# Staging W2 with W1 and the biases in one DMA, one register load for four experts, and rings of four quads, in a fused attention and mixture-of-experts kernel

## The chip, the cores and the metric

The kernel runs on one core of a Trainium2 chip. The metric is the device time of one execution in microseconds. The kernel before took 394.96 us (median of 3 runs, 392.66 to 395.66).

## The reference

The input x is 16 sequences of 256 tokens with 128 features, all in float32. A modulation table, six rows of 128 per sequence, comes from a small product. Then two blocks follow:

```
mod = silu(c) @ wmod                       # 6 rows of 128 per sequence
h = layernorm(x) * (1 + ca) + sa
x = x + ga * attention(h)                  # relu(q), relu(k) * decay, causal, no softmax
h = layernorm(x) * (1 + cb) + sb
w, idx = top_k(h @ Wg.T + bg, 2); w = softmax(w)
y[e] = relu(h @ W1[e].T + b1[e]) @ W2[e].T + b2[e]     # 8 experts, 128 -> 256 -> 128
x = x + gb * (sum over the two chosen experts of w * y[e])
```

## The kernel before, in words

**Groups and periods.** The 4,096 tokens are worked in 8 groups of 512 (two sequences). The program has 8 periods; period p finishes the attention of group p, begins that of group p + 1, and has five slots (`ffn(period, slot)`) into which expert work is set by the table `PLAN`. Each engine has its own written-out program in the same order of periods and slots, and each runs it strictly in order.

**Routed groups.** Groups 0 to 6 are routed, in five chunks: groups (0), (1), (2, 3), (4, 5), (6). VectorE computes for each token of a chunk two slot numbers, so that tokens of one expert lie together, padded to tiles of 128. `slots_of` also writes `tile_expert`, the expert of each tile, and raises `experts_known`. POOL then scatters the rows to the HBM buffer `h_slots` (L414, one indirect DMA per 128 rows; two buffers, used by chunks in turn). A chunk has 15 or 23 tiles, 91 in all. Four tiles make a quad (the last of a chunk has three): quads 0 to 3 are chunk 0, 4 to 7 chunk 1, 8 to 13 chunk 2, 14 to 19 chunk 3, 20 to 23 chunk 4. Group 7 is not routed: it is computed by all eight experts at the end (the dense units).

**Staging.** For each quad SP runs `stage(q)`: it waits until VectorE took the results of quad q - 3 (`y_taken`) and until the experts are known; for each tile it loads the expert number into a register (L336) and copies that expert's W1, b2 and b1 from `wall` to `wst` in SBUF (L338); then it waits for the chunk's scatters and loads the quad's rows to `xg` (L341). `store_y(q)` (L348) writes a quad's results to HBM. The rings `xg`, `wst` and `yq` have three places. Within a chunk the store of q - 2 follows the stage of q, and the last two stores of a chunk stand ahead of the first stage of the next.

**One tile (a unit).** TensorE computes the hidden layer (`hidden`, from `wst` and `xgT`), ScalarE adds b1 and applies relu (L522), and TensorE computes the output (`output`) one unit later, so its order is hidden(u), output(u - 1). W2 lies in its own buffer `w2`, and the output matmul addresses it by a register that TensorE loads from `tile_expert` (L1036). All matmuls are issued by the helper at L905, so rows are told apart by their tiles: "hidden<-xgT,wst" and "y<-w,relu". At place 1 of a quad TensorE transposes the next quad's rows (L1010), and ScalarE copies them to `xgT` (L513). At the end of a quad VectorE adds b2 into `yq` (L760); the next quad's first output waits for that.

**Gathers.** `gather(g)` on POOL (L426, eight indirect DMAs) fetches both results of each token once the last quads of its chunk are stored. It comes in POOL's order at the end of period 3 for group 0, period 4 for group 1, period 7 for groups 2 and 3, and after it for the rest. Gather 1 stands behind the 16 scatters of chunk 2 and ahead of rstd (L402) of group 5. ScalarE weighs the first result (L503, part<-yg) after the units listed in `FINALS`, VectorE adds the second and ends the group.

Of the kernel before, what the change touches and what calls it, by code (L numbers as in the profile page):

```python
# [10 lines left out]
ALU = mybir.AluOpType  # L11
# [3 lines left out]
P = 128  # L15
B, S, D = 16, 256, 128
# [18 lines left out]
Q = 4  # L35
WALL = H + D + HB
RING = 3

# [6 lines left out]
MAX_GROUPS = max(len(groups) for groups in CHUNKS)  # L45
MAX_TILES = max(TILES)
SLOTS = (MAX_TILES + Q - 1) // Q * Q * P

# [80 lines left out]
def adaln_block(nc, x, w_att, column_inputs, row_inputs, w1t, w2t, b2, wmod, out, gate_rows):  # L129
    ctx = ExitStack()  # L130
    with ctx:
# [18 lines left out]
        wall = sb("wall", [P, E, WALL])  # L150
        w2 = sb("w2", [P, E, HB, D])
        b2_rows = sb("b2_rows", [E, D])
# [19 lines left out]
        c_silu = sb("c_silu", [P, B])  # L172
        wm = sb("wm", [P, 6, D])
        r_raw = sb("r_raw", [B, 4, D])
        r_sign = sb("r_sign", [B, 2, D])
        r_abs = sb("r_abs", [B, 2, D])
        r_out = sb("r_out", [B, 4, D])
# [63 lines left out]
        scaled = sb("scaled", [P, J, D])  # L241
        acc = sb("acc", [P, J, D])

# [58 lines left out]
        @block.sync  # L302
        def _(sp):
            sp.dma_start(x_all[:, 0:J, :], x_dram[:, 0:J, :]).then_inc(in_x[0], 16)
            sp.dma_start(watt[:].rearrange("p m n -> p (m n)"), w_att).then_inc(in_watt, 16)
            sp.dma_start(x_all[:, J:2 * J, :], x_dram[:, J:2 * J, :]).then_inc(in_x[1], 16)
            sp.dma_start(wall[:, :, 0:H], w1t.rearrange("p (e h) -> p e h", e=E)).then_inc(in_w1, 16)
            sp.dma_start(b2_rows[:], b2[0:E, :]).then_inc(in_b2_rows, 16)
            sp.wait_ge(rows_ready, 3)
            sp.dma_start(mod_rows, r_out[:].rearrange("b m d -> b (m d)")).then_inc(rows_stored, 16)  # L310
            sp.wait_ge(rows_stored, 16)

            def rows_of(some, loaded):
                sp.dma_start(rows[:, some].rearrange("p b m n -> p (b m n)"),
                             mod_rows[some, :].rearrange("b n -> (b n)").partition_broadcast(P)).then_inc(loaded, 16)

            rows_of(slice(0, BG), rows_in[0])
            sp.dma_start(x_all[:, 2 * J:, :], x_dram[:, 2 * J:, :]).then_inc(in_x[2], 16)
            rows_of(slice(BG, 2 * BG), rows_in[1])
            sp.wait_ge(pool_const, 9)  # L320
            wide = zeros[:].unsqueeze(1).to_broadcast([P, SLOTS // TG, TG])
            sp.dma_start(h_slots[0].rearrange("(p a t) d -> p a (t d)", p=P, a=SLOTS // TG), wide).then_inc(cleared[0], 16)
            rows_of(slice(2 * BG, B), rows_in[2])
            sp.dma_start(w2[:].rearrange("p e h n -> p (e h n)"), w2t).then_inc(in_w2, 16)
            sp.dma_start(wall[:, :, H:H + D],
                         b2[0:E, :].rearrange("e d -> (e d)").partition_broadcast(P).rearrange(
                             "p (e d) -> p e d", e=E)).then_inc(in_b2, 16)
            sp.dma_start(h_slots[1].rearrange("(p a t) d -> p a (t d)", p=P, a=SLOTS // TG), wide).then_inc(cleared[1], 16)

            def stage(q):  # L330
                quad, r = QUADS[q], q % RING
                if q >= RING:
                    sp.wait_ge(y_taken, QUAD_OUTPUT[q - RING] + 1)
                sp.wait_ge(experts_known, quad.chunk + 1)
                for i in range(quad.size):
                    e = sp.value_load(tile_expert[0:1, quad.chunk, quad.first + i:quad.first + i + 1],  # L336
                                      min_val=0, max_val=E - 1)
                    sp.dma_start(wst[:, r, i, :], wall[:, bass.ds(e, 1), :].rearrange("p e n -> p (e n)")).then_inc(  # L338
                        w_loaded[r], 16)
                sp.wait_ge(scattered[quad.chunk], 16 * K * J * len(CHUNKS[quad.chunk]))  # L340
                sp.dma_start(xg[:, r, 0:quad.size, :],  # L341
                             h_slots[quad.chunk % 2].rearrange("(t p) d -> p t d", p=P)[:, quad.first:quad.first + quad.size, :]
                             ).then_inc(x_loaded[r], 16)

            def store_y(q):
                quad = QUADS[q]
                sp.wait_ge(y_taken, QUAD_OUTPUT[q] + 1)
                sp.dma_start(y_slots[quad.chunk].rearrange("(t p) d -> p t d", p=P)[:, quad.first:quad.first + quad.size, :],  # L348
                             yq[:, q % RING, 0:quad.size, :]).then_inc(y_stored[q % RING], 16)

            sp.wait_ge(in_w1, 16)
            sp.wait_ge(in_b2, 16)
            sp.wait_ge(b1_placed, 1)
            for c, last in enumerate(LAST_QUAD):
                first = LAST_QUAD[c - 1] + 1 if c else 0
                for q in range(first, last + 1):
                    stage(q)
                    if q >= first + 2:
                        store_y(q - 2)
                store_y(last - 1)  # L360
                store_y(last)
            sp.wait_ge(stored, 16 * (G - 1 + BG))
# [88 lines left out]
        def _(act):  # L451
# [6 lines left out]
            nc.scalar.activation(c_sig[:], c_in, ACT.Sigmoid).then_inc(c_sig_done, 1)  # L458
            nc.scalar.copy(wall[:, :, H + D:WALL], b1.rearrange("p (e h) -> p e h", e=E)).then_inc(b1_placed, 1)

# [54 lines left out]
            def relu_of(u):  # L515
                unit, before = UNITS[u], RELUS[u - 1] if u else 0
                if unit.expert is None:
                    act.wait_ge(z_mm, RELUS[u])
                    ps = hidden_ps[RING_AT["unit", u, 0] % 2]
                    staged = wst[:, unit.quad % RING, unit.place, H + D:WALL]  # L520
                    for hb in range(HB):
# [22 lines left out]
            act.wait_ge(rows_mm, 1)  # L544
            nc.scalar.copy(r_raw[:].rearrange("b m d -> b (m d)"), bank_e[0:B, :]).then_inc(rows_taken, 1)
            a_of(0)
# [30 lines left out]
        def _(dve):  # L577
# [168 lines left out]
            def start_sums():  # L746
# [3 lines left out]
                dve.wait_ge(b2_mm, 1)  # L750
                nc.vector.tensor_copy(acc[:].rearrange("p j d -> p (j d)"), bank_d[:]).then_inc(acc_step, 1)

            def take_y(u):
                unit = UNITS[u]
                dve.wait_ge(y_mm, OUTPUTS[u] + 1)
                if unit.expert is None:
                    q, size = unit.quad, QUADS[unit.quad].size
                    if q >= RING:
                        dve.wait_ge(y_stored[q % RING], 16 * (q // RING))
                    nc.vector.tensor_tensor(yq[:, q % RING, 0:size, :], y_ps[:, 0:size * D].rearrange("p (j d) -> p j d", j=size),  # L760
                                            wst[:, q % RING, 0:size, H:H + D], ALU.add).then_inc(y_taken, 1)
                    return
# [76 lines left out]
            def make_rows():  # L839
                dve.wait_ge(rows_taken, 1)  # L840
                two = r_raw[:, 0:4:3, :]
                nc.vector.tensor_scalar(r_sign[:], two, 0.0, 2.0, ALU.is_ge, ALU.mult).then_inc(rows_step, 1)
                nc.vector.scalar_tensor_tensor(out=r_abs[:], in0=two, scalar=-1.0, in1=two, op0=ALU.mult,
                                               op1=ALU.max).then_inc(rows_step, 1)
                nc.vector.tensor_copy(r_out[:, 1, :], r_raw[:, 1, :]).then_inc(rows_ready, 1)
                nc.vector.tensor_scalar_add(r_out[:, 2, :], r_raw[:, 2, :], 1.0).then_inc(rows_ready, 1)
                dve.wait_ge(rows_step, 2)
                nc.vector.tensor_scalar_max(r_abs[:], r_abs[:], G_LEAST).then_inc(rows_step, 1)
                dve.wait_ge(rows_step, 3)
                nc.vector.scalar_tensor_tensor(out=r_out[:, 0:4:3, :], in0=r_sign[:], scalar=-1.0, in1=r_abs[:],  # L850
                                               op0=ALU.add, op1=ALU.mult).then_inc(rows_ready, 1)
# [51 lines left out]
        def _(pe):  # L903
# [126 lines left out]
            def output(u):  # L1030
                unit = UNITS[u]
                pe.wait_ge(relu_done, RELUS[u])
                if unit.expert is None:
                    if unit.place == 0 and unit.quad:
                        pe.wait_ge(y_taken, QUAD_OUTPUT[unit.quad - 1] + 1)
                    e = pe.value_load(tile_expert[0:1, unit.chunk, unit.tile:unit.tile + 1], min_val=0, max_val=E - 1)  # L1036
                    for hb in range(HB):
                        last = mm(y_ps[:, unit.place * D:(unit.place + 1) * D], relu[:, u % 2, hb, 0:P],
                                  w2[:, bass.ds(e, 1), hb, :].rearrange("p e d -> p (e d)"), start=hb == 0, stop=hb == HB - 1)
                    if u in OUTPUTS:  # L1040
# [3 lines left out]
                for j in range(J):  # L1044
                    ps = bank_a if unit.expert == E - 1 and j >= JB else y_ps
                    for hb in range(HB):
                        last = mm(ps[:, j * D:(j + 1) * D], relu[:, u % 2, hb, j * P:(j + 1) * P],
                                  w2[:, unit.expert, hb, :], start=hb == 0, stop=hb == HB - 1)
                    if unit.expert == E - 1 and j % JB == JB - 1:
# [4 lines left out]
            def ffn(period, slot_no):  # L1054
                for u in units_of(period, slot_no):
                    if UNITS[u].expert is None and UNITS[u].tile == 0:
                        pe.wait_ge(experts_known, UNITS[u].chunk + 1)
                        if u == 0:
                            pe.wait_ge(in_w2, 16)
                    for q in prefetched(u):  # L1060
# [81 lines left out]
```

## Time and profile before

| | |
|---|---|
| median of the runs | 394.96 us |
| lowest, highest | 392.66, 395.66 us |
| profiled execution, its own time | 390.4 us |
| its span | 388.6 us |
| busy: TensorE matmul / weight load | 263.4 (68%) / 205.5 us |
| busy: VectorE / ScalarE / POOL | 162.9 / 137.0 / 129.2 us |
| mean granted TensorE clock | 0.831 of 2.4 GHz |
| DMA packets | 52.54 MB, mean 135 GB/s |
| q1, SP's queue | 42.28 MB, 32.6% of 16 engines |
| tiles of weights, wst<-wall | 91 DMAs of 193 KB, 2.2 us to landing |
| rows of a quad, xg<-h_slots | 19 of 256 KB (and 5 of 192), 3.1 us |

The profile is of one execution. PE is TensorE's matmuls, PEld its weight loads, DVE VectorE, ACT ScalarE, POOL GpSimd, SP SyncE; a q behind a name (SPq, PEldq) marks the engine's sequencer or queue. Times count from the span's start. In a row of the timeline the bracket gives the idle time of the engine just before the piece and what ended it; "issue" is idle time that nothing the profile shows explains.

### The profile page before, as it was taken

Reading aid. Unit: us, or ns where it says so; the run is one execution under the profiler, and the core shown is the slowest. Engines: PE = TensorE matmul, PEld = TensorE weight load, DVE = VectorE, ACT = ScalarE, POOL = GpSimd, SP = SyncE. Lnnn points to the kernel's source line nnn. Section 1 sums busy time; section 2 is a strip of 40 time slices with the busy share of each in tenths; the row PEclk is TensorE's granted clock in tenths of the full one; section 3 lists DMA queues with packets and bytes.
Section 4 is the critical chain, followed back from the end, with each engine's and each line's share of the span. In section 5 each row is a group of like instructions: output and inputs, shape, how many; then the busy total and the mean of one; then the engine's idle time right before and its main releaser. Section 6 shows DMA issues by size and latency. Waiting matters only on the chain.

```text
span 388.6 us, 5375 instructions
## 1 busy us (share of the span) xinstructions
PE 263.4 (68%) x1467; PEld 205.5 (53%) x1467; DVE 162.9 (42%) x659; ACT 137.0 (35%) x358; POOL 129.2 (33%) x150
## 2 busy tenths in 40 slices
PE   6786845888329783926577777458597605878993
PEld 4455434757328573523376546347596504755763
DVE  4748753724203445836453722540022500011755
ACT  2222323417214363222165415215424402444550
POOL 5002460451000171477610375077720047300430
PEclk9888685969857998866999989957959955899999
DMA  6599615240252322211835242265733257421121
GB/s 218 164 394 394 231 58 185 83 142 29 96 188 88 110 69 63 104 46 49 254 104 189 91 150 76 90 213 161 228 118 117 74 182 230 138 69 47 54 56 54
DMA packets 51851, 52.54 MB, mean 135 GB/s; under 512 B 4568, under 2 KB 46944, under 8 KB 51568
## 3 DMA queue, kind: packets, MB, share of 16 engines
q1 hardware_dynamic: 43424, 42.28, 32.6%
q0 software_dynamic: 3584, 7.35, 6.6%
q10 hardware_dynamic: 4816, 2.58, 2.3%
q8 instruction: 13, 0.21, 0.2%
q14 instruction: 14, 0.11, 0.1%
HBM read 19.30 MB, written 14.91 MB: 88 GB/s over the span
## 4 chain that ended last, share of the span: by engine, by line
PE 24%; issue 11%; SPq 9%; DMA 6%; DVE 6%; POOL 5%; ACT 2%; ACTq 0%; POOLq 0%; DVEq 0%
PE y L905 11%; PE hidden L905 9%; DMA xg<-h_slots 5%; SPq L338 4%; SPq L336 4%; POOL h_slots L414 4%; PE hidden L1010 2%; ACT relu L522 1%; DVE yq L760 1%; POOL yg L426 1%; DMA h_slots<-h,slot 1%; PE bank_b L905 1%; PE bank_a L905 1%; DVE acc L765 1%; DVE part L778 1%
## 5 line engine op out<-in xcount | busy, mean ns | idle before, releaser
L905 PE MATMUL y<-w,relu 128*128 (+1 forms) x484 | 83.7, 307 | 36.5 <-ACT relu L522 14.9
L905 PEld LDWEIGHTS y<-w,relu 128*128 128x128 f32 x484 | 67.9, 207 | 52.9 <-issue 52.8
L414 POOL DMA_INDIRECT h_slots<-h,slot x56 | 55.0, 982 | 86.5 <-issue 50.2
L522 ACT ACTIVATE relu<-hidden,wst 128x128 f32<-128x128 f32 x182 | 56.5, 364 | 66.1 <-PE hidden L905 64.3
L426 POOL DMA_INDIRECT yg<-y_slots,slot x56 | 54.0, 964 | 75.7 <-DMA y_slots<-yq 30.4
L905 PE MATMUL hidden<-xgT,wst 128*128 128x128 f32 x364 | 65.5, 310 | 3.6 <-issue 2.9
L905 PEld LDWEIGHTS hidden<-xgT,wst 128*128 128x128 f32 x364 | 57.1, 224 | 5.5 <-issue 4.2
L760 DVE TENSOR_TENSOR yq<-y,wst 128x512 f32<-128x512 f32 (+1 forms) x24 | 15.9, 664 | 95.6 <-PE y L905 95.6
L1010 PE MATMUL hidden<-ident,xg 128*128 128x128 f32 x91 | 18.8, 342 | 40.0 <-DMA xg<-h_slots 40.0
L513 ACT COPY xgT<-hidden 128x512 f32<-128x512 f32 (+1 forms) x24 | 13.5, 563 | 65.1 <-PE hidden L1010 65.1
L1010 PEld LDWEIGHTS hidden<-ident,xg 128*128 128x128 f32 x91 | 13.2, 175 | 42.9 <-issue 42.9
L402 POOL TENSOR_TENSOR rstd<-var_eps,half_power 128x4 f32<-128x4 f32 x8 | 8.3, 1034 | 64.3 <-DVE var_eps L585 64.3
L464 ACT ACTIVATE h<-bank_a,mod 128x256 f32<-128x256 f32 x16 | 8.1, 558 | 32.5 <-PE bank_a L916 32.5
L905 PE MATMUL bank_b<-watt,h 128*128 128x128 f32 x64 | 17.2, 354 | 0.0
L486 ACT ACTIVATE xn<-x_all,shift,rstd 128x128 f32<-128x128 f32 x32 | 13.1, 484 | 10.5 <-DVE shift L653 10.5
L529 ACT ACTIVATE relu<-hidden,column_data 128x512 f32<-128x512 f32 x16 | 11.0, 687 | 12.7 <-PE hidden L905 12.7
L905 PE MATMUL hidden<-h2T,wall 128*128 128x512 f32 x32 | 15.1, 596 | 0.0
L621 DVE TENSOR_TENSOR v<-bank_b,rows 128x256 f32<-128x256 f32 x16 | 6.0, 418 | 20.2 <-PE bank_b L905 20.2
L398 POOL TENSOR_TENSOR rstd_in<-var_in,half_power 128x4 f32<-128x4 f32 x8 | 8.2, 1026 | 17.4 <-DVE var_in L585 17.3
L596 DVE TENSOR_SCALAR xn_in<-x_all,mv_in,rstd_in 128x128 f32<-128x128 f32 x32 | 9.1, 350 | 11.1 <-POOL rstd_in L398 11.1
L905 PE MATMUL bank_b<-h,watt 128*128 128x512 f32 x16 | 12.8, 895 | 1.2 <-ACT h L464 1.2
L916 PE MATMUL bank_a<-ident,xn_in 128*128 128x128 f32 x32 | 6.5, 338 | 9.3 <-DVE xn_in L596 8.6
(140 smaller groups left out, 355.1 us busy)
## 6 DMA issues: line engine op xcount, KB each, us to landing
wst<-wall SPq DMA_DIRECT2D x91, 193.0 KB, 2.2
xg<-h_slots SPq DMA_DIRECT2D x19, 256.0 KB, 3.1
y_slots<-yq SPq DMA_DIRECT2D x19, 256.0 KB, 2.3
h_slots<-zeros SPq DMA_DIRECT2D x2, 1536.0 KB, 14.8
rows<-mod_rows SPq DMA_DIRECT2D x1, 3072.0 KB, 15.7
out_dram<-x_all ACTq DMA_DIRECT2D x7, 256.0 KB, 2.3
wall<-w1t_dram SPq DMA_DIRECT2D x1, 1024.0 KB, 9.3
rows<-mod_rows SPq DMA_DIRECT2D x2, 512.0 KB, 6.5
```

Source lines behind the costliest of these rows:

```text
L336: e = sp.value_load(tile_expert[0:1, quad.chunk, quad.first + i:quad.first + i + 1], min_val=0, max_val=E - 1)
L338: sp.dma_start(wst[:, r, i, :], wall[:, bass.ds(e, 1), :].rearrange("p e n -> p (e n)")).then_inc(w_loaded[r], 16)
L414: nc.gpsimd.indirect_dma_start(h_slots[c % 2], bass.IndirectOffsetOnAxis(ap=slot[:, g, j, k:k + 1], axis=0), h2[:, g % 4, j, :], None).the ...
L426: nc.gpsimd.indirect_dma_start(yg[:, g % 2, j, k, :], None, y_slots[c], bass.IndirectOffsetOnAxis(ap=slot[:, g, j, k:k + 1], axis=0)).then ...
L486: nc.scalar.activation(xn[:, j, :], x_all[:, g * J + j, :], ACT.Identity, scale=rstd[:, j:j + 1], bias=shift[:, j:j + 1]).then_inc(xn2, 1)
L513: nc.scalar.copy(xgT[:, q % 2, 0:size], hidden_ps[RING_AT["rows", q] % 2][:, 0:size]).then_inc(xgT_done, 1)
L522: last = nc.scalar.activation(relu[:, u % 2, hb, 0:P], ps[:, hb * P:(hb + 1) * P], ACT.Relu, bias=staged[:, hb:hb + 1])
L529: nc.scalar.activation(relu[:, u % 2, hb, :], hidden_ps[RING_AT["unit", u, hb] % 2][:], ACT.Relu, bias=b1[:, at:at + 1]).then_inc(relu_don ...
L596: nc.vector.tensor_scalar(xn_in[:, j, :], x_all[:, g * J + j, :], mv_in[:, j, 0:1], rstd_in[:, j:j + 1], ALU.subtract, ALU.mult).then_inc( ...
L760: nc.vector.tensor_tensor(yq[:, q % RING, 0:size, :], y_ps[:, 0:size * D].rearrange("p (j d) -> p j d", j=size), wst[:, q % RING, 0:size, ...
L905: return nc.tensor.matmul(dst, lhsT, rhs, start=start, stop=stop)
L1010: last = nc.tensor.transpose(ps[:, i * P:(i + 1) * P], xg[:, r, i, :], ident[:])
```

## The change

W2 loses its buffer and moves into `wall`, between W1 and b2; a tile's staging DMA now carries W1, W2, b2 and b1 (642 instead of 386 words per partition). The output matmul reads W2 from `wst` at a fixed address, and the register load and two waits on TensorE go. SP loads the experts of a quad with one call. The rings have four places, and SP's order is store(q - 4), stage(q) throughout, with four stores at the end. To make room, `acc` shares the memory of `zeros`, and `wm` and the `r_` buffers that of `yg`.

```diff
-WALL = H + D + HB
-RING = 3
+W2_AT, B2_AT, B1_AT = H, 2 * H, 2 * H + D
+WALL = B1_AT + HB
+RING = 4
...
-MAX_TILES = max(TILES)
-SLOTS = (MAX_TILES + Q - 1) // Q * Q * P
+MAX_TILES = (max(TILES) + Q - 1) // Q * Q
+SLOTS = MAX_TILES * P
...
-        w2 = sb("w2", [P, E, HB, D])
...
-        acc = sb("acc", [P, J, D])
+        acc = zeros[:].rearrange("p (j d) -> p j d", j=J)
+        early = yg[:].rearrange("p g j k d -> p (g j k) d")
+        wm = early[:, 0:6, :]
+        r_raw = early[0:B, 6:10, :]
+        r_sign, r_abs = early[0:B, 10:12, :], early[0:B, 12:14, :]
...
-            sp.dma_start(w2[:].rearrange("p e h n -> p (e h n)"), w2t).then_inc(in_w2, 16)
-            sp.dma_start(wall[:, :, H:H + D],
+            sp.dma_start(wall[:, :, W2_AT:B2_AT], w2t.rearrange("p (e h) -> p e h", e=E)).then_inc(in_w2, 16)
+            sp.dma_start(wall[:, :, B2_AT:B1_AT],
...
-                for i in range(quad.size):
-                    e = sp.value_load(tile_expert[0:1, quad.chunk, quad.first + i:quad.first + i + 1],
-                                      min_val=0, max_val=E - 1)
+                _, experts = nc.values_load_multi_w_load_instructions(
+                    tile_expert[0:1, quad.chunk, quad.first:quad.first + quad.size], engines=(mybir.EngineType.SP,),
+                    min_val=0, max_val=E - 1)
+                for i, e in enumerate(experts):
                     sp.dma_start(wst[:, r, i, :], wall[:, bass.ds(e, 1), :].rearrange("p e n -> p (e n)")).then_inc(
                         w_loaded[r], 16)
...
+            sp.wait_ge(in_w2, 16)
...
-            for c, last in enumerate(LAST_QUAD):
-                first = LAST_QUAD[c - 1] + 1 if c else 0
-                for q in range(first, last + 1):
-                    stage(q)
-                    if q >= first + 2:
-                        store_y(q - 2)
-                store_y(last - 1)
-                store_y(last)
+            for q in range(len(QUADS)):
+                if q >= RING:
+                    store_y(q - RING)
+                stage(q)
+            for q in range(len(QUADS) - RING, len(QUADS)):
+                store_y(q)
...
-                    e = pe.value_load(tile_expert[0:1, unit.chunk, unit.tile:unit.tile + 1], min_val=0, max_val=E - 1)
+                    staged = wst[:, unit.quad % RING, unit.place, W2_AT:B2_AT]
                     for hb in range(HB):
                         last = mm(y_ps[:, unit.place * D:(unit.place + 1) * D], relu[:, u % 2, hb, 0:P],
-                                  w2[:, bass.ds(e, 1), hb, :].rearrange("p e d -> p (e d)"), start=hb == 0, stop=hb == HB - 1)
+                                  staged[:, hb * D:(hb + 1) * D], start=hb == 0, stop=hb == HB - 1)
...
                 for u in units_of(period, slot_no):
-                    if UNITS[u].expert is None and UNITS[u].tile == 0:
-                        pe.wait_ge(experts_known, UNITS[u].chunk + 1)
-                        if u == 0:
-                            pe.wait_ge(in_w2, 16)
                     for q in prefetched(u):
```

The rest of the diff replaces buffer names and the offsets `H` and `H + D` by the new ones.

## Rows read from the trace of the kernel before

**Rows 1.** Waits of TensorE: engine, line, waited for: us in total, times, longest us.
```profile
PE hidden L1010 <- DMA xg<-h_slots: 40.0, 13, 9.6
PE y L905 <- ACT relu L522: 14.9, 15, 1.3
PE y L905 <- issue: 10.9, 25, 0.7
PE y L905 <- DVE yq L760: 7.8, 3, 3.8
```
**Rows 2.** The register load at L1036: duration in ns, min/median/max, first and last start.
```profile
L1036 PEldq TENSOR_LOAD <-tile_expert x91: 295/303/645, 65.9 to 352.1; - x91
```
**Rows 3.** Timeline around one output matmul: start us, us, instruction, idle before.
```profile
134.13 0.63 ACT L522 ACTIVATE relu<-hidden,wst 128x128 f32<-128x128 f32 x2 [2.06 <-PE hidden L905]
...
135.54 0.71 PE L905 MATMUL y<-w,relu 128*128 x4 [0.55 <-issue]
```
**Rows 4.** Waits of TensorE in 102 to 122, 249 to 268, 312 to 353.6; then quad 17.
```profile
PE hidden L1010 <- DMA xg<-h_slots: 10.5, 2, 7.7
...
PE hidden L1010 <- DMA xg<-h_slots: 3.8, 2, 2.6
...
PE hidden L1010 <- DMA xg<-h_slots: 14.6, 3, 9.6
...
280.39 0.63 PE L1010 MATMUL hidden<-ident,xg 128*128 128x128 f32 x4 [2.51 <-DMA xg<-h_slots]
```
**Rows 5.** Lines L336 and L338 on SP: duration in ns, min/median/max.
```profile
L336 SPq TENSOR_LOAD <-tile_expert x91: 262/269/611, 43.4 to 338.8; - x91
...
L338 SPq DMA_DIRECT2D wst<-wall x91: 493/494/552, 44.3 to 339.5; - x91
```
**Rows 6.** Timeline of SP: rows of quad 8, tiles of quads 9 and 10.
```profile
183.45 0.37 SPq L341 DMA_DIRECT2D xg<-h_slots  x1
184.59 4.06 SPq L338 DMA_DIRECT2D wst<-wall  x4
...
190.34 4.33 SPq L338 DMA_DIRECT2D wst<-wall  x4
```
**Rows 7.** Stretches: us, busy of PE, PEld, DVE, ACT, POOL; PEclk, DMA share, GB/s.
```profile
103.30:107.30 4.00, 0.00 (x0) 0.00 (x0) 1.12 (x9) 0.59 (x3) 0.00 (x0) 0.59 0.48 169
...
102.60:121.10 18.50, 7.24 (x32) 6.50 (x32) 1.98 (x18) 4.25 (x12) 0.00 (x0) 0.54 0.54 181
...
249.00:268.00 19.00, 10.80 (x47) 9.55 (x48) 6.86 (x41) 4.43 (x14) 11.32 (x12) 0.55 0.63 200
...
312.00:332.70 20.70, 7.48 (x31) 6.58 (x32) 0.02 (x1) 3.04 (x8) 13.49 (x15) 0.51 0.68 211
```
**Rows 8.** Timeline of POOL and ScalarE around gathers 0 and 1.
```profile
146.38 0.94 POOL L426 DMA_INDIRECT yg<-y_slots,slot  x1 [0.30 <-issue]
...
150.29 1.28 ACT L503 ACTIVATE part<-yg,share 128x128 f32<-128x128 f32 x4 [2.69 <-DMA yg<-y_slots,slot]
...
182.10 1.00 POOL L426 DMA_INDIRECT yg<-y_slots,slot  x1 [0.30 <-issue]
...
191.89 1.05 POOL L402 TENSOR_TENSOR rstd<-var_eps,half_power 128x4 f32<-128x4 f32 x1
...
197.14 1.27 ACT L503 ACTIVATE part<-yg,share 128x128 f32<-128x128 f32 x4
```
**Rows 9.** DMA queues in 184 to 189: packets, MB, share of 16 engines.
```profile
q0 software_dynamic: 114, 0.21, 14.4%
```
**Rows 10.** DMA issues: count, KB each, median us from issue to landing.
```profile
y_slots<-yq SPq DMA_DIRECT2D x19, 256.0 KB, 2.3
```
**Rows 11.** Timeline of SP: the stores of quads 16 and 23.
```profile
290.97 0.37 SPq L348 DMA_DIRECT2D y_slots<-yq  x1
...
354.21 0.36 SPq L348 DMA_DIRECT2D y_slots<-yq  x1
```
**Rows 12.** Groups by line, 102.6 to 121.1: busy us, mean ns, idle before.
```profile
L905 PE MATMUL y<-w,relu 128*128 x8 | 2.2, 435 | 0.0
```

More of the change, by code:

```diff
@@ L172, in adaln_block @@
         c_silu = sb("c_silu", [P, B])
[L173 to L176, printed above, removed]
         r_out = sb("r_out", [B, 4, D])
@@ L458, in _ @@
             nc.scalar.activation(c_sig[:], c_in, ACT.Sigmoid).then_inc(c_sig_done, 1)
-            nc.scalar.copy(wall[:, :, H + D:WALL], b1.rearrange("p (e h) -> p e h", e=E)).then_inc(b1_placed, 1)
+            nc.scalar.copy(wall[:, :, B1_AT:WALL], b1.rearrange("p (e h) -> p e h", e=E)).then_inc(b1_placed, 1)
             def modulate(g, dst, ps, shift_at, done):
@@ L519, in relu_of @@
                     ps = hidden_ps[RING_AT["unit", u, 0] % 2]
-                    staged = wst[:, unit.quad % RING, unit.place, H + D:WALL]
+                    staged = wst[:, unit.quad % RING, unit.place, B1_AT:WALL]
                     for hb in range(HB):
@@ L544, in _ @@
             act.wait_ge(rows_mm, 1)
-            nc.scalar.copy(r_raw[:].rearrange("b m d -> b (m d)"), bank_e[0:B, :]).then_inc(rows_taken, 1)
+            nc.scalar.copy(r_raw.rearrange("b m d -> b (m d)"), bank_e[0:B, :]).then_inc(rows_taken, 1)
             a_of(0)
@@ L750, in start_sums @@
                 dve.wait_ge(b2_mm, 1)
-                nc.vector.tensor_copy(acc[:].rearrange("p j d -> p (j d)"), bank_d[:]).then_inc(acc_step, 1)
+                nc.vector.tensor_copy(acc.rearrange("p j d -> p (j d)"), bank_d[:]).then_inc(acc_step, 1)
             def take_y(u):
@@ L760, in take_y @@
                     nc.vector.tensor_tensor(yq[:, q % RING, 0:size, :], y_ps[:, 0:size * D].rearrange("p (j d) -> p j d", j=size),
-                                            wst[:, q % RING, 0:size, H:H + D], ALU.add).then_inc(y_taken, 1)
+                                            wst[:, q % RING, 0:size, B2_AT:B1_AT], ALU.add).then_inc(y_taken, 1)
                     return
@@ L841, in make_rows @@
                 two = r_raw[:, 0:4:3, :]
-                nc.vector.tensor_scalar(r_sign[:], two, 0.0, 2.0, ALU.is_ge, ALU.mult).then_inc(rows_step, 1)
-                nc.vector.scalar_tensor_tensor(out=r_abs[:], in0=two, scalar=-1.0, in1=two, op0=ALU.mult,
+                nc.vector.tensor_scalar(r_sign, two, 0.0, 2.0, ALU.is_ge, ALU.mult).then_inc(rows_step, 1)
+                nc.vector.scalar_tensor_tensor(out=r_abs, in0=two, scalar=-1.0, in1=two, op0=ALU.mult,
                                                op1=ALU.max).then_inc(rows_step, 1)
@@ L847, in make_rows @@
                 dve.wait_ge(rows_step, 2)
-                nc.vector.tensor_scalar_max(r_abs[:], r_abs[:], G_LEAST).then_inc(rows_step, 1)
+                nc.vector.tensor_scalar_max(r_abs, r_abs, G_LEAST).then_inc(rows_step, 1)
                 dve.wait_ge(rows_step, 3)
-                nc.vector.scalar_tensor_tensor(out=r_out[:, 0:4:3, :], in0=r_sign[:], scalar=-1.0, in1=r_abs[:],
+                nc.vector.scalar_tensor_tensor(out=r_out[:, 0:4:3, :], in0=r_sign, scalar=-1.0, in1=r_abs,
                                                op0=ALU.add, op1=ALU.mult).then_inc(rows_ready, 1)
@@ L1047, in output @@
                         last = mm(ps[:, j * D:(j + 1) * D], relu[:, u % 2, hb, j * P:(j + 1) * P],
-                                  w2[:, unit.expert, hb, :], start=hb == 0, stop=hb == HB - 1)
+                                  wall[:, unit.expert, W2_AT + hb * D:W2_AT + (hb + 1) * D], start=hb == 0, stop=hb == HB - 1)
                     if unit.expert == E - 1 and j % JB == JB - 1:
```

## The prediction

> **What bounds the kernel now.** I read the waits of each engine first, then those of TensorE in order of time, then the queues of SP and POOL. TensorE runs the whole program in one fixed order and is busy for 68% of the span; the other engines mostly wait for it. So what counts is where TensorE itself stands still. Two kinds of stall make up most of that [rows 1]. It waits 40.0 us, 13 times, for a quad's rows (xg), and 33.6 us, 43 times, ahead of an output matmul: 14.9 put down to the relu, 10.9 to nothing (issue), 7.8 to VectorE's copy.
>
> The second kind is largely the register load of L1036, one per tile [rows 2]. One case shows it: the relu ends at 134.13 + 0.63 = 134.76, but the output matmul that needs it starts at 135.54, 0.78 later, with 0.55 of idle time counted [rows 3]. TensorE's queue waits for the relu, then loads a register (0.30), checks it and computes an address, and only then issues.
>
> The first kind falls at the starts of chunks: 10.5 us in two waits where quad 4 starts, 3.8 for quads 14 and 15, and 14.6 for quads 20 to 22; at 280.39 quad 17 adds 2.5 [rows 4]. With three buffers and the old order, SP begins a chunk's first quad only after the last store of the chunk before.
>
> **The change, part by part.**
>
> *The load on TensorE goes.* An idle "issue" wait before y disappears whole (10.9). Of a relu or copy wait 0.7 goes, since after the semaphore only the matmul is left: 18 x 0.7 = 12.6. Together 23.5 us. Not all of it arrives: ScalarE needs 0.63 per tile plus about 0.25 of latency, and TensorE with two halves of 0.45 needs 0.9, so ScalarE is late next. Also, the end of period 3 waits for a gather on POOL's clock, not for TensorE: ScalarE reaches part<-yg and waits 2.69 there [rows 8]. I take 19.5.
>
> *A ring of four, and stores that no longer close a chunk.* Quads 4, 14 and 20 can be staged while the last quads of the chunk before are still computed, because their rows were scattered long before. That removes 10.5 + 3.8 + 2.5 + 14.6 = 31.4 us of xg waits. The first quads of chunks 0 and 2 don't gain, since they wait for the scatter (SP issues quad 8's rows at 183.45 as soon as it ends) and then for SP's pace [rows 6].
>
> *SP's stage of a quad.* It now takes 190.34 - 184.59 = 5.75 us, four times a load (0.27), checks, a DMA issue (0.49) and what lies between, then the rows [rows 5, 6]. One load for four saves three loads with their gap, 3 x 0.30 = 0.9, so 4.85. The ends: no gain at all if the four registers are fetched one by one (5.75), and 1.8 if checks go too (3.95). I take 4.85, nearest to the rows, as the checks stay.
>
> The Trainium skill (Runtime: NRT & Kernel Launch, section Instruction fetch mechanics) says that a register load costs about 200 ns per register even in bulk. By that the stage would be 5.45, an estimate, and the total about 2 us later. No row here loads more than one register, so the trace doesn't decide it.
>
> *Heavier tiles.* A tile grows from 386 to 642 words a partition, 193 to 321 KB. While SP stages alone, the 16 DMA engines are 0.48 busy with a tile of 193 KB every 1.19 us [rows 7], so 0.57 us of all engines per tile. By bytes the new tile costs 0.95, and a quad 3.8; at the same rate rows and store add 2 x 0.76. That is 5.3 per quad against 4.85 + 0.45 (a store) for SP, and gathers take 14.4% besides [rows 9]: 6.2. TensorE's own pace for a quad alone, 4 x 0.9 and 0.5 for the transposes, is 4.1 to 4.6, so from quad 16 on the DMA may be the slower one, but TensorE starts with the ring full. I charge 3 us there. Below: nothing; above: rival B. The issue of a DMA (0.49) I leave as it is, since it still has 128 partition rows; scaled by bytes it would be 0.82, which only stretches the stage back to about 6.2.
>
> The Trainium skill puts the ceiling of the fabric at 435 GB/s (DMA: Bandwidth & Descriptors, Where 436 GB/s comes from). By it a quad with rows and store (1.84 MB) would take about 4.2, an estimate, and the 3 us charged would be near nothing.
>
> *Clock.* After the long waits TensorE is granted the lower level: 0.54 of 2.4 GHz over 102.6 to 121.1, 0.55 over 249 to 268, 0.51 over 312 to 332.7, with 7.2, 10.8 and 7.5 us of busy time [rows 7]. Without the waits half of the first and third comes back (3.6 + 3.7), and of the second, where waits for the routing stay, 2. Together 9.3. Ends: nothing, and 13.
>
> *What the new order costs: a stall at gather 1.* Stores of quads 5, 6 and 7 now stand on SP behind the staging of 8, 9 and 10, and quad 8's rows wait for the scatter of chunk 2. Call its end T = 183.45. SP then issues rows (0.45), store 5 (0.45), stage 9 (4.85), store 6 (0.45), stage 10 (4.85), then store 7 at T + 11.05. A store lands 2.3 after its issue [rows 10], so the first gather can start at T + 13.5; now it starts at 182.10, before T [rows 8]. Eight gathers are 1.25 apart, and in period 3 the last (146.38) was followed by part<-yg at 150.29, 3.9 later. So ScalarE gets group 1's rows at T + 13.5 + 8.8 + 3.9 = 209.6, where it now goes on at 197.14: a stall of 12.5 us for ScalarE and with it everything. POOL's rstd for group 5, now at 191.89 behind the gathers, moves to about 207 and hides in the same stall. TensorE then falls to the lower clock; the row of 102.6 to 121.1 prices that at about 4. Together 16.5. Ends: 9 (stages of 3.95, no clock loss) and 24 (stages of 6.2, store behind a full queue). Other gathers don't suffer: store 3 and store 13 are out 10 us before POOL reaches gathers 0 and 2, and store 19 follows its copy within 2 us.
>
> *With no cost:* W2 at start-up is now 1,024-byte pieces, its landing hidden, as SP needs it only once experts are known; the shared buffers (wm, r_raw, acc) add no wait, since the first gather comes in period 3 and acc is used in the last. The waits for experts_known and in_w2 on TensorE were met long before.
>
> **The sum.** -19.5 - 31.4 + 3 - 9.3 + 16.5 = -40.7. The profiled execution took 390.4 (span 388.6), so 349.7. The median of the runs, 394.96, stands 4.6 above it and the runs 2.3 to 5.3; I add the lower end and give **352 us**.
>
> **Rivals.**
> - *A, the load of four doesn't merge.* The stage stays 5.75. SP-paced quads (1, 2, 9, 10) and the stall (two stages) each get 0.9 later: about 355. Nothing speaks against it but the instruction's name. Chance 0.10.
> - *B, the DMA engines become the bound.* A quad costs 7.5 instead of 6.2 or less, for instance as landing in SBUF beside gathers is slower. From store 16 (290.97) to store 23 (354.21) lie seven quads in 63 us [rows 11]; the forecast has about 36, this gives 52.5, and 3 more at the chunk starts: 371. For it: share already 0.68 over 312 to 332.7. Against: the share is 0.48 when staging. Chance 0.11.
> - *C, the relu, not the load, holds the outputs, and the clock doesn't recover.* Half of 19.5 and all 9.3 are lost: 352 + 19 = 371. For it: at the lower clock the load is hidden anyway (no idle time before y over 102.6 to 121.1) [rows 12]. Against: the 0.78 of rows 3. Chance 0.14. B and C together: 390, within 1%, chance 0.04.
> - *D, slower: full DMA engines slow POOL.* The scatters of chunk 2 and the gathers of groups 0, 1 and 6, 40 DMAs, are on the path, 1.25 us apart. If heavier tiles on the same engines double that, 50 us come on top: 402. It decides only once a POOL DMA takes over 2.2 us. Against: it takes 0.94 even at a share of 0.68. Chance 0.05.
>
> **From these to the numbers.** The forecast itself has 0.56. The likeliest case spans 338 to 364 by its bounds; B and C reach to 374, so the range is 336 to 374. About 1% is what a measurement tells from no change: faster 0.91, within 1% 0.04, slower 0.05.
>
> **What would show it.** Waits of TensorE before y put down to issue near zero, and 33.6 us in all down to about 12. No xg wait at quads 4, 14 and 20. SP's stages 4.85 apart with one register load each. The first gather of group 1 some 13 us after quad 8's rows, and a wait of ScalarE for yg of some 12 us. A DMA share near 1 from quad 16 on would speak for B. I am wrong if the stall at gather 1 exceeds 25 us, or if xg waits come back in the middle of chunks.

## The result and the profile after

The changed kernel took 342.05 us (median of 3 runs, 337.4 to 343.02) against 394.96 before: the ratio is 0.8625, with a 95% interval of 0.8522 to 0.8727. The forecast was 352, with a range of 336 to 374. On another chip, in 4 runs beside 7 of the kernel before, it took 343.56 against 395.09, ratio 0.8706 (0.8623 to 0.8790). The rows below are from that second series, whose profiled execution took 339.12 us (span 337.3), as the first series' profile fell in a slower state of the chip.

> The changed kernel once more, as the base for the others on this chip. All theories: 337 to 343 us, ratio to the kernel before 0.86 to 0.87. A ScalarE wait of some 14 us for the gather of group 1 should show again if it is no accident of one execution.

The busy times of the changed kernel, first the engines' part of its page, then the waits of TensorE (us in total, times, longest us), which answer to [rows 1]:

```profile
PE 248.2 (74%) x1467; PEld 197.7 (59%) x1467; DVE 162.9 (48%) x659; ACT 135.9 (40%) x358; POOL 129.2 (38%) x150
...
PE y L907 <- ACT relu L524: 19.5, 11, 14.3
...
PE y L907 <- DVE yq L762: 8.9, 7, 3.1
...
PE hidden L1012 <- DMA xg<-h_slots: 8.2, 4, 2.8
```

The waits for rows fell from 40.0 to 8.2 us. Those ahead of an output fell from 33.6 to 28.4, and one of them alone is 14.3: without it 14.1 are left, and none put down to issue. TensorE was busy for 248.2 us with the same 1,467 matmuls that took 263.4 before. That makes -31.8 - 33.6 + 28.4 - 15.2 = -52.2, and a wait for VectorE's routing (so_far) grew by 1.7, to 13.3. With it the sum is -50.5; the profiled execution is 51.3 shorter.

The long wait is the stall at the gather of group 1. The timelines of SP, POOL and ScalarE answer to [rows 6, 8]:

```profile
162.30 0.37 SPq L344 DMA_DIRECT2D xg<-h_slots  x1
162.71 0.51 SPq L351 DMA_DIRECT2D y_slots<-yq  x1
164.77 2.73 SPq L341 DMA_DIRECT2D wst<-wall  x4
167.56 0.88 SPq L344 DMA_DIRECT2D xg<-h_slots  x1
168.48 0.57 SPq L351 DMA_DIRECT2D y_slots<-yq  x1
170.99 2.46 SPq L341 DMA_DIRECT2D wst<-wall  x4
173.49 0.90 SPq L344 DMA_DIRECT2D xg<-h_slots  x1
174.43 0.67 SPq L351 DMA_DIRECT2D y_slots<-yq  x1
...
178.99 0.98 POOL L428 DMA_INDIRECT yg<-y_slots,slot  x1 [17.98 <-DMA y_slots<-yq]
...
190.31 1.28 ACT L505 ACTIVATE part<-yg,share 128x128 f32<-128x128 f32 x4 [14.16 <-DMA yg<-y_slots,slot]
```

Quad 8's rows go out at 162.30, when the scatter ends. Behind them stand store 5, stage 9, store 6, stage 10 and, at 174.43, store 7. POOL idles 17.98 us for it, and ScalarE then 14.16.

Two stretches of the changed kernel, with the columns of [rows 7]: first the window of 102.6 to 121.1, in which quads 4 and 5 end, then the one in which quads 14 to 20 are computed.

```profile
102.60:121.10 18.50, 16.42 (x117) 13.93 (x116) 12.10 (x43) 9.62 (x26) 4.81 (x5) 1.00 0.27 87
...
245.30:289.00 43.70, 35.06 (x273) 31.46 (x271) 15.35 (x51) 25.68 (x80) 21.63 (x23) 1.00 0.94 304
```

The granted clock was 0.54 in the first window before and is 1.00 now. It is 1.00 over the second too, at a DMA share of 0.94.

### The profile page after: what moved, and what is told of

Same layout as the page of the kernel before. It is cut to its first block, busy times and chain, and to the rows that moved or that the text cites. A ratio compares the mean times of both kernels' runs of the same rounds, so it can differ in the third digit from the quotient of the medians.

```text
span 340.8 us, 4852 instructions
## 1 busy us (share of the span) xinstructions
PE 253.0 (74%) x1467; PEld 202.9 (60%) x1467; DVE 163.4 (48%) x659; ACT 136.1 (40%) x358; POOL 129.2 (38%) x150
## 4 chain that ended last, share of the span: by engine, by line
PE 21%; SPq 11%; issue 9%; POOL 8%; DVE 6%; DMA 4%; ACT 4%; POOLq 0%; DVEq 0%
PE y L907 9%; PE hidden L907 7%; SPq L341 5%; POOL h_slots L416 4%; POOL yg L428 3%; SPq L337 3%; SPq L351 2%; DMA xg<-h_slots 2%; SPq L344 2%; ACT relu L524 1%; DMA y_slots<-yq 1%; PE bank_b L907 1%; PE bank_e L907 1%; PE hidden L1012 1%; ACT xn L488 1%
## 5 line engine op out<-in xcount | busy, mean ns | idle before, releaser
L907 PE MATMUL y<-wst,relu 128*128 128x128 f32 x364 | 64.6, 304 | 28.3 <-ACT relu L524 19.3
L524 ACT ACTIVATE relu<-hidden,wst 128x128 f32<-128x128 f32 x182 | 56.0, 365 | 50.5 <-PE hidden L907 47.8
L907 PEld LDWEIGHTS y<-wst,relu 128*128 128x128 f32 x364 | 53.3, 210 | 32.9 <-ACT relu L524 23.4
L907 PE MATMUL hidden<-xgT,wst 128*128 128x128 f32 x364 | 63.9, 304 | 5.5 <-issue 4.1
L907 PEld LDWEIGHTS hidden<-xgT,wst 128*128 128x128 f32 x364 | 54.6, 215 | 8.1 <-issue 5.0
L762 DVE TENSOR_TENSOR yq<-y,wst 128x512 f32<-128x512 f32 (+1 forms) x24 | 15.9, 663 | 52.5 <-PE y L907 52.5
L1012 PE MATMUL hidden<-ident,xg 128*128 128x128 f32 x91 | 17.5, 324 | 7.3 <-DMA xg<-h_slots 7.3
L466 ACT ACTIVATE h<-bank_a,mod 128x256 f32<-128x256 f32 x16 | 8.1, 558 | 31.8 <-PE bank_a L918 31.8
L907 PE MATMUL bank_b<-watt,h 128*128 128x128 f32 x64 | 18.2, 372 | 0.0
L1012 PEld LDWEIGHTS hidden<-ident,xg 128*128 128x128 f32 x91 | 13.3, 170 | 8.3 <-issue 6.4
L907 PEld LDWEIGHTS y<-wall,relu 128*128 128x128 f32 x120 | 14.2, 191 | 5.7 <-issue 5.7
L907 PE MATMUL y<-wall,relu 128*128 128x128 f32 x120 | 14.9, 277 | 1.6 <-DVE den L772 1.6
L505 ACT ACTIVATE part<-yg,share 128x128 f32<-128x128 f32 x28 | 8.9, 391 | 17.0 <-DMA yg<-y_slots,slot 17.0
```

The source lines that it names most:

```text
L505: nc.scalar.activation(part1[:, j, :], yg[:, g % 2, j, 0, :], ACT.Copy, scale=share[:, g, 0, j:j + 1]).then_inc(part1_done, 1)
L524: last = nc.scalar.activation(relu[:, u % 2, hb, 0:P], ps[:, hb * P:(hb + 1) * P], ACT.Relu, bias=staged[:, hb:hb + 1])
L907: return nc.tensor.matmul(dst, lhsT, rhs, start=start, stop=stop)
L1012: last = nc.tensor.transpose(ps[:, i * P:(i + 1) * P], xg[:, r, i, :], ident[:])
```

## The experiments

The kernels ran in three series of four (the changed kernel again with 1 to 3, then 4 to 7, then 8 to 11), each series on one chip and beside its own runs of the kernel before. Experiments 4 to 7 have no interval: of the seven runs of the kernel before on that chip one took 382.92 us and the other six 389.2 to 392.8, so what is counted there against the median, 391.06, would be 8 us less against the quickest. "Kernel 1" is the kernel of experiment 1, "kernel 8" that of experiment 8.

**1. The order of the stores and the stall.** SP writes the stores of quads 4 to 7 before it stages quad 8:

```diff
-            for q in range(len(QUADS)):
-                if q >= RING:
-                    store_y(q - RING)
-                stage(q)
-            for q in range(len(QUADS) - RING, len(QUADS)):
-                store_y(q)
+            done = 0
+            for q in range(len(QUADS)):
+                due = 2 * RING if q == 2 * RING else q - RING + 1
+                while done < due:
+                    store_y(done)
+                    done += 1
+                stage(q)
+            for q in range(done, len(QUADS)):
+                store_y(q)
```

> The changed kernel, but SP writes the stores of quads 4 to 7 before it stages quad 8, so that they don't stand behind the scatter of chunk 2. Theory S (the order of the stores costs the 14 us stall): the gather of group 1 follows the scatter at once, the wait of ScalarE for it falls from 14 us to under 2, some lower-clock time goes too, total 342 - 14 - 2 = 326 us, ratio about 0.825. Rival: the stall only hides other work of the period (rstd on POOL, quads 9 and 10 waiting for rows beside the gathers), and 338 us or more stay.

327.01 us (323.39 to 327.88); ratio 0.8294 (0.8215 to 0.8372). In its timeline the gather follows the scatter at once, and ScalarE does not wait:

```profile
158.66 0.96 POOL L419 DMA_INDIRECT h_slots<-h,slot  x1 [0.31 <-issue]
159.93 1.01 POOL L431 DMA_INDIRECT yg<-y_slots,slot  x1 [0.30 <-issue]
...
176.83 1.27 ACT L508 ACTIVATE part<-yg,share 128x128 f32<-128x128 f32 x4
```

The stall and its cause are shown: 16.5 us by moving three stores (5, 6 and 7; store 4 stood ahead of stage 8 already), as the sum had priced it (16.5, bounds 9 and 24). Quad 9 then waits 5.1 us for rows instead of 2.8; its tiles now move beside the gathers, which may be why.

**2. Ring or order.** The changed kernel with rings of four, but the old order of stages and stores (the loop removed in the diff of the change).

> The changed kernel with rings of four, but with SP's old order: within a chunk the store of q - 2 after the stage of q, and both last stores of a chunk ahead of the next chunk's first stage. Theory R (the order, not the fourth buffer, removes the waits at the chunk starts): waits for rows of about 10, 4 and 13 us come back at quads 4, 14 and 20, with some lower clock (7), and the stall at gather 1 (14 + 2) goes: 342 + 27 + 7 - 16 = 360 us. Rival (the fourth buffer is what counts): the waits stay away and the total falls to about 326.

371.53 us (367.69 to 375.43, the two quickest at 368); ratio 0.9357 (0.9249 to 0.9465). Theory R holds, and my 360 was too low:

```profile
PE hidden L1014 <- DMA xg<-h_slots: 47.9, 14, 10.4
...
103.65 1.08 PE L1014 MATMUL hidden<-ident,xg 128*128 128x128 f32 x4 [7.59 <-DMA xg<-h_slots]
```

With four buffers and the old order TensorE waits 47.9 us for rows, 39.7 more than with the new order, and 7.59 at quad 4, as before the change. I had counted only the chunk starts (27). Against kernel 1, which has the new order without the stall, the old order costs 44.5 us by the medians, and 41 by its two quickest runs. The fourth buffer is worth little without the new order: experiment 5 has the old order with three buffers and four loads on SP, and its waits for rows are 50.7 us against 47.9 here. Whether the new order needs the fourth buffer isn't shown, as the new order with three was not run.

**3. Four loads on SP.** The loop of `value_load` back in `stage`, all else as changed.

> The changed kernel with one register load per tile on SP again instead of one per quad. Theory M (a stage gets 0.5 to 0.9 us longer, which counts where SP sets the pace: quads 1, 2 and the two stages inside the stall at gather 1): 342 + 1.5 + 1.5 = 345 us. Rival (the load of four costs as much as four loads, or DMA sets the pace): 342, unchanged. Rival (SP sets the pace from quad 16 on): 350.

343.93 us (340.02 to 345.32), ratio 0.8708 (0.8613 to 0.8803), against 343.56: no difference that this can tell. The loads, first here, then in the changed kernel (ns, min/median/max):

```profile
L338 SPq TENSOR_LOAD <-tile_expert x91: 262/283/1128, 45.2 to 295.4; - x91
```
```profile
L337 SPq TENSOR_LOAD <-tile_expert x24: 297/532/2734, 43.1 to 286.9; - x24
```

At best four registers take 297 ns where one takes 262, so the load itself merges. In the median the one load takes 532 ns, where four take 4 x 283: about half of the load time goes, less than at best. Even so the whole time doesn't show it.

**4. The load on TensorE put back.** As changed, with W2 still carried in the tile but read from the full table:

```diff
-                    staged = wst[:, unit.quad % RING, unit.place, W2_AT:B2_AT]
+                    e = pe.value_load(tile_expert[0:1, unit.chunk, unit.tile:unit.tile + 1], min_val=0, max_val=E - 1)
+                    staged = wall[:, bass.ds(e, 1), W2_AT:B2_AT].rearrange("p e d -> p (e d)")
```

> The changed kernel, but TensorE again loads the expert number ahead of each output matmul and reads W2 from the full table by that register (the tile carries W2 all the same). Theory L (the load is worth what the prediction took for it, 19.5 us, as the relu is late only seldom): 343 + 19 = 362 us, with about 25 us of waits before y. Rival C (the relu holds the outputs anyway): 347 us at most.

375.74 us (369.22 to 379.63) beside 391.06 before (382.92 to 392.84). Its waits ahead of an output:

```profile
PE y L907 <- ACT relu L524: 32.3, 17, 14.8
PE y L907 <- issue: 16.9, 30, 2.4
...
PE y L907 <- DVE yq L762: 8.0, 3, 3.8
```

These are 57.2 us, of which the stall is 14.8, against 28.4 in the changed kernel. So here the load costs 28.8 us of waits and some 32 of time (375.7 to 343.6, on two chips; 30 between the two profiled executions). That is more than the 19 expected, and rival C is out. In the kernel before the waits ahead of outputs were 33.6 us, here they are 42.4 without the stall. The mean granted clock is 0.88 in this execution, 0.83 in that of the kernel before, and the load may show more at the full clock; this was not tested.

**5. Only the load on TensorE gone.** W2 in the tile and a fixed address, but rings of three, the old order and four loads per quad.

> The kernel before with W2 in the tile and no register load on TensorE; rings of three, the old order and four loads per quad stay. Theory L: 395 - 19.5, and some 3 us back for the heavier tiles, whose rows land later at the chunk starts: 378 us. Rival (TensorE then only waits longer for rows, because each quad is staged on demand with three buffers): 388 us or more, with waits for rows up from 40 to over 50 us.

374.99 us (373.56 to 381.74) beside 391.06: 16 us faster. The engines' busy times, then the waits of TensorE:

```profile
PE 254.9 (69%) x1467; PEld 204.9 (55%) x1467; DVE 163.1 (44%) x659; ACT 136.3 (37%) x358; POOL 129.5 (35%) x150
...
PE hidden L1013 <- DMA xg<-h_slots: 50.7, 15, 10.9
...
PE y L908 <- DVE yq L763: 8.9, 7, 3.1
PE y L908 <- ACT relu L525: 5.4, 11, 1.2
```

Ahead of outputs 14.3 us are left of 33.6: 19.3 go, where I took 19.5. But 10.7 come back as waits for rows. Both the theory and its rival were half right. The waits alone would make 8.6 us. TensorE's busy time fell too, from 263.4 to 254.9, though the mean granted clock is 0.82 here and was 0.83: 8.6 + 8.5 = 17.1, and the profiled execution is 16.8 shorter than that of the kernel before.

**6. Only ring and order.** Light tiles, the load on TensorE, four loads on SP; rings of four and the new order.

> The kernel before with rings of four and the new order of SP only; the tile is light, W2 has its own columns, TensorE loads its register, SP loads four times per quad. By the terms of the prediction: 395 - 31.4 - 9.3 + 16.5 = 371 us. Rival (without the faster TensorE the fourth buffer and the order bring less, and the stall more): 380 us or more.

371.73 us (369.83 to 378.33) beside 391.06: 19 us faster. That meets the forecast of 371, but this was made against 395, so as a gain it is 19 where 24 were expected. Waits for rows are 6.2 us, and the stall is there:

```profile
PE y L908 <- ACT relu L525: 33.7, 20, 15.3
...
PE hidden L1013 <- DMA xg<-h_slots: 6.2, 3, 2.9
```

Alone the two parts bring 16 and 19 us; the whole change brings 51 to 53. The parts need each other: a faster TensorE waits for rows unless they are staged ahead (10.7 us in experiment 5), and rows staged ahead leave TensorE at its register load (42.4 us of waits in experiment 4). How much more the whole brings is less sure, as it ran on other chips: against the 395 of the other series' kernel before the parts would bring 20 and 23, and the merged load on SP, which neither part has, may hold up to 4 (experiment 10). That leaves a surplus of 4 to 16 us.

**7. The gather of group 0.** In kernel 1 ScalarE still waits 4.2 us for the gather of group 0. Here, with kernel 1's order of stores, POOL runs that gather ahead of the rstd of group 5's input:

```diff
+                if p == 3:
+                    gather(0)
                 if p + 2 < G:
                     rstd_of_in(p + 2)
```

> The kernel with the stores of quads 4 to 7 ahead of stage 8, and POOL's gather of group 0 placed ahead of the rstd of the input of group 5 in period 3, where ScalarE still waits 4.2 us for it. Theory G (the end of period 3 is bound by POOL's gather): 327 - 4 = 323 us. Rival (the late rstd of group 5's input makes TensorE wait as long): 327 us, unchanged.

325.25 us (322.44 to 327.06) beside 391.06. The wait at the gather is gone and the largest waits for so_far sank (14.3 to 10.6 in total). But waits for rows rose from 10.8 to 12.1, and as a ratio the time is 0.832 of that chip's runs before, where kernel 1 stood at 0.829. So the time can't tell it from no change.

**8. The rstd of group 6's input.** On top of 7, POOL computes it in period 4 after two scatters of the middle part instead of six:

```diff
-                    scatter(c, J, J + K + J)
+                    scatter(c, J, J + K if p == 4 else J + K + J)
...
-                        scatter(c, J + K + J, None)
+                        scatter(c, J + K if p == 4 else J + K + J, None)
```

> As the kernel with early stores and the early gather of group 0, and in period 4 POOL computes the rstd of the input of group 6 after two scatters of its middle part instead of six, where TensorE waits 5.3 us for the normalised input. Theory P (that wait is on the path): 325 - 4 = 321 us. Rival (quad 8's rows wait for the end of the same scatters, so the time only moves to that wait): 325 us, unchanged, with a longer wait for rows at quad 8.

320.58 us (320.41 to 321.90) beside 392.12; ratio 0.8183 (0.8123 to 0.8243). It is the fastest kernel of this study, 21 to 23 us under the changed one. The waits for the normalised input fell from 9.3 to 3.5 us. Its waits for rows rose from 12.1 to 14.9 us, with 2.98 at quad 8, so the rival was partly right. Its interval still touches that of kernel 1.

**9. Heavier tiles alone.** The kernel before with 256 more words per partition in each tile, never read (with one more load of W2 at the start, and `acc` in the memory of `zeros` to make room):

```diff
-WALL = H + D + HB
+PAD = H
+WALL = H + D + HB
+WALL_ALL = WALL + PAD
...
-        wst = sb("wst", [P, RING, Q, WALL])
+        wst = sb("wst", [P, RING, Q, WALL_ALL])
```

> The kernel before, but each tile's DMA carries 256 words per partition more (W2 once more, never read); nothing else gains from it. Theory H (heavier tiles delay the rows at chunk starts by some 0.8 us each and land in 3.2 instead of 2.2 us): 395 + 3 to 6 us. Rival (the DMA engines have room): 395 us, within 1%. Rival B of the prediction: 410 us or more.

398.27 us (395.71 to 402.39); ratio 1.0131 (1.0027 to 1.0236), about 5 us. A tile lands in 3.0 instead of 2.2 us, a quad's rows in 3.4 instead of 3.1, and TensorE waits 43.0 instead of 40.0 us for rows. The 3 us that I charged were meant for another place, the stretch from quad 16 on in the new order. Here the largest new wait is at quad 20, the start of a chunk (11.2 us against 9.65), so that the two numbers agree is luck. Rival B's 410 is out for this kernel.

**10. One load per quad alone.** The kernel before with the merged load on SP, nothing else.

> The kernel before with one register load per quad on SP instead of one per tile, nothing else. Theory M (SP's stage, on demand with three buffers, is on the path at most of the 13 waits for rows, and gets 0.5 to 0.9 us shorter): 395 - 8 = 387 us. Rival (the load of four costs what four loads cost): 395 us.

387.89 us (384.36 to 392.99); ratio 0.9888 (0.9776 to 1.0001), 4 us by the medians. The interval just takes in no change, so the times alone don't show a gain. The profile, taken of the quickest run, agrees with one: TensorE waits 32.3 us for rows instead of 40.0.

**11. Weights ahead of the scatter.** On top of 8, at the starts of chunks 0 and 2 SP stages the weights of four quads, then waits for the scatter and issues four quads' rows:

```diff
+                ahead = RING if q in (0, 2 * RING) else 1
+                due = q - RING + ahead
...
+                for some in range(q, q + ahead):
+                    stage(some)
+                for some in range(q, q + ahead):
+                    stage_rows(some)
+                q += ahead
```

> As the kernel with early stores, early gather 0 and early rstd, and at the starts of chunks 0 and 2 SP stages the weights of four quads before it waits for the scatter, then issues the four quads' rows. Theory W (SP's pace after the scatter makes quads 1 and 9 late): the waits for rows at quads 1 and 9 vanish, 321 - 6 = 315 us. Rival (the DMA engines or the scatter itself hold the rows): 320 us or more.

324.16 us (322.22 to 325.17); ratio 0.8272 (0.8209 to 0.8335), 3.6 slower than kernel 8, where 315 was expected. Its timeline of SP, the register loads among those fifteen tiles (ns, min/median/max), and TensorE at quad 0:

```profile
44.59 17.05 SPq L341 DMA_DIRECT2D wst<-wall  x15
61.69 2.54 SPq L347 DMA_DIRECT2D xg<-h_slots  x4
...
L337 SPq TENSOR_LOAD <-tile_expert x3: 901/929/2243, 47.1 to 56.3; - x3
...
65.70 1.12 PE L1027 MATMUL hidden<-ident,xg 128*128 128x128 f32 x4 [7.27 <-DMA xg<-h_slots]
```

The waits at quads 1 and 9 vanished as expected. But fifteen tiles took SP 17.05 us, 4.1 of it in three register loads, and that is longer than the scatter of chunk 0, so quad 0 waits 7.27 instead of 1.0. For the waits the theory was right; the edit was wrong for chunk 0. Weights ahead at chunk 2 alone was not tried.

## Why the prediction was right, and where its steps were off

**The load on TensorE: the term that was mis-sized.** Its waits are right in place and size, 19.5 against 19.3 alone (experiment 5) and 33.6 to 14.1 in the whole (waits without the stall). What the term left out is busy time. TensorE's busy time fell by 15.2 us in the whole. Summed over the stretches that are granted 1.2 GHz, TensorE is busy for 80.1 us in the kernel before and for 59.9 in the changed one, so the clock gives back half of the difference, 10.1 (an estimate, which takes work to last twice as long at half the clock), and 5.1 are left. Experiment 5, with rings, order and mean clock nearly as before, agrees: 8.5 us less busy, of which 3.7 are clock by the same sum (80.1 to 72.8), so that 4.8 are left. In experiment 4, with everything changed but this load, the same count comes out 10 us above the changed kernel. So the load was worth about 5 us more than its waits. Why the matmuls count as busy for longer beside it was not isolated. I also didn't see that its waits would grow, to 42.4, had it stayed beside the ring.

**Waits for rows.** 31.4 forecast, and 3 charged for heavier tiles; 31.8 measured. All 31.4 went: none is left at quads 4, 5, 14, 15, 17, 20, 21 and 23 (the third of the waits that I gave to quads 20 to 22 was quad 23's, 1.6 us). Some 2.7 more went at quads 9, 11 and 16. The charge of 3 has its counterpart in one new wait, at quad 22, whose rows took 5.3 us to land:

```profile
284.98 5.33 DMA xg<-h_slots
...
290.45 0.63 PE L1012 MATMUL hidden<-ident,xg 128*128 128x128 f32 x4 [2.21 <-DMA xg<-h_slots]
```

I had put the gain down to the ring and the order together. Experiment 2 shows that the ring without the order doesn't bring it; the order without the ring was not run.

**SP's stage.** Off: 4.85 forecast. Without a store the stages of quads 1 and 2 start 5.3 apart:

```profile
58.41 2.46 SPq L341 DMA_DIRECT2D wst<-wall  x4
...
63.73 2.44 SPq L341 DMA_DIRECT2D wst<-wall  x4
```

The load of four between them takes 0.94 us rather than 0.27, and the issue of the rows 0.69. Rival A, that the load of four costs what four cost, is out (297 against 262 ns at best). The 3 us that it was priced at aren't seen either: experiment 3, which has four loads, shows no difference.

**The stall at gather 1.** Right: 14.2 us of ScalarE's wait against 12.5, and 16.5 in time in experiment 1. Within it, two terms missed in opposite ways. The store was out at T + 12.1 instead of 11.05 and took 3.8 to land instead of 2.3, perhaps as two quads of tiles stand ahead of it; the last gather's data came 2.5 after its start, not 3.9.

**The clock: mis-sized too.** I gave back 9.3 us and charged 4 for the stall, 5.3 net; by the count above it was 10.1. The 4.8 between them and the load's 5.1 are the 9.9 us by which the busy time fell further than forecast. The profiled execution, at 339.1, is 10.6 under the sum of 349.7; the other misses (waits for rows shorter by 3.4 than forecast, a stall longer by 1.7, so_far longer by 1.7) cancel. The step that failed is the list of stretches. I counted nothing for 281.5 to 291.8, where TensorE is busy for 9.96 us at 1.2 GHz, and took only part of 249 to 268, because routing waits stay there; in the changed kernel the clock is at 1.00 from 245.3 on. The charge for the stall was a little high at most:

```profile
183.80:197.50 13.70, 3.82 (x18) 3.82 (x19) 7.38 (x25) 5.16 (x15) 5.87 (x6) 0.50 0.22 63
```

In these 13.7 us at 1.2 GHz, which begin within the stall, TensorE is busy for 3.82, so at most 1.9 are lost there. Over the whole kernel the busy time at 1.2 GHz is 59.9 with the stall and 53.3 without it (experiment 1), which makes 3.3.

**The last quads.** From the copy of quad 16 to that of quad 23 I forecast 36 us (63 before); it is 38. The DMA share is 0.94 over most of it, but rival B's 52.5 us didn't come: TensorE waits only the 2.2 us at quad 22 for rows.

**The median.** I added 2.3 for the distance of the runs from the profile. It was 4.4 in the second series.

The Trainium skill's figure of about 200 ns per register even in bulk (Runtime: NRT & Kernel Launch, section Instruction fetch mechanics) stands there beside the register loads that the runtime adds around a kernel. It does not hold for this load from SBUF: 35 ns more for three more registers, at best.

## What to carry to other kernels

Ask of each in-order queue what stands behind its longest wait: here three stores behind a wait for a scatter cost 16.5 us, and moving them, with the work the changed kernel already had, gave a kernel at 327 and, with two steps on POOL, 320.6. Two waits that follow each other in one loop can be worth more removed together than each alone (51 against 16 + 19, a surplus of 4 to 16 us), because each takes over when the other goes. When waits go, check the busy time as well: here 5 us went with a register load and 10 with the clock, and counting waits alone explains only half of experiment 5. For the clock, list every stretch at the lower level and the work in it, not only those beside the longest waits.

## What the runs showed of the hardware

A register load on SP of four values takes 297 ns to 2.7 us, 532 in the median, in the changed kernel, and 297 ns to 1.1 us, 514 in the median, in experiment 10, whose tiles are light. A load of one takes 262 to 611 ns, 269 in the median, in the kernel before. So the long loads don't need the heavier tiles. A DMA issue just ahead isn't enough to lengthen a load either: 67 of the single loads before come 0.04 us after the issue of a tile and take 268 in the median. The issue of a tile takes 0.51 us in the median and up to 1.86 in the changed kernel. In experiment 11 SP needs 17.05 us for fifteen tiles at a DMA share of 0.79 (43 to 61 us), but none of these issues takes over 0.6; three register loads among them take 0.90, 0.93 and 2.24. What lengthens a load was not isolated.

Tiles from SBUF to SBUF, with rows, stores and gathers to and from HBM beside them, ran at a DMA share of 0.94 and 304 GB/s for 43.7 us. POOL's indirect DMAs still took 0.94 to 1.03 us each there, which puts rival D out.
